# Splitting the recurrence's x1 tiles by column halves, with the second half's block borders half a block later

### What does this kernel compute?

```python
x = x + _L0_conv_ref(_ln_c(x), w_qkv, w_out, b_out, g)
t = _to_tokens(x)
t = t + _L0_ffn_ref(_ln_t(t), W, V, gamma, beta)
x = _from_tokens(t, x)
# inside _L0_ffn_ref: Wx = batch-normalised (t @ W.T), Vt = V.T
def step(yt, wx_t):
    yt = jax.nn.sigmoid(wx_t + yt @ Vt)
    return (yt, yt)
y0 = jnp.zeros((B, H))
_, ys = jax.lax.scan(step, y0, jnp.swapaxes(Wx, 0, 1))
```

### What was edited?

The x1 scratch, the two x1 tiles and their semaphores exist once per column half. Half 0 keeps its block borders; block k of half 1 holds the steps from 32 before to 32 after the beginning of block k of half 0, and its first block wraps around to the segment's last 32 steps. SyncE stores and reloads each half by itself: half 1 in the middle of a block of half 0, half 0 at its end, 8 DMAs each, with a wait for landing between stores and reload. The first 32 and last 32 steps of half 1 go out in DMAs of 32 steps (rows of 128 bytes in place of 256). In the first stage, each chunk of the second eight images is written to the scratch in 3 DMAs in place of 2. The `x1_st` waits count 48 for a chunk.

```diff
-    x1_s = nc.dram_tensor("x1_scratch", (NB, C, COLS, T), F32).ap()
+
+
+    x1_s = [nc.dram_tensor(f"x1_scratch{c}", (NB, C, CC, T), F32).ap() for c in range(2)]
...
-        x1_in = [sem(f"x1_in{p}") for p in range(2)]
-        out_st = [sem(f"out_st{p}") for p in range(2)]
+        x1_in = [[sem(f"x1_in{c}{p}") for p in range(2)] for c in range(2)]
+        out_st = [[sem(f"out_st{c}{p}") for p in range(2)] for c in range(2)]
...
-        x1_t = [sb("x1_t0", [C, COLS, T])]
+        x1_t = [[sb("x1_t00", [C, CC, T]), None], [sb("x1_t10", [C, CC, T]), None]]
         if COLS * T < 10240:
             sb("gap", [C, 10240 - COLS * T])
-        x1_t.append(sb("x1_t1", [C, COLS, T]))
+        for c in range(2):
+            x1_t[c][1] = sb(f"x1_t{c}1", [C, CC, T])
...
-        out_v = out.rearrange("b c (j k t) -> k c b j t", k=NB, t=T)
+        out_v = out.rearrange("b c (j n) -> c b j n", n=SEG)
...
-        def load_x1(sp, blk, p):
-            sp.dma_start(x1_t[p][:], x1_s[bass.ds(blk, 1)].rearrange("o c s t -> (o c) s t")).then_inc(x1_in[p], 16)
+        def load_x1(sp, c, blk, p):
+            sp.dma_start(x1_t[c][p][:], x1_s[c][bass.ds(blk, 1)].rearrange("o c s t -> (o c) s t")).then_inc(x1_in[c][p], 16)
+
+        def place(c, p, g):
+
+            if c == 0:
+                return p, g
+            return (p, g + NG // 2) if g < NG // 2 else (1 - p, g - NG // 2)
 
         def scan_dma(sp):
             def load_r(blk, p):
@@ -325,37 +335,72 @@
             load_r(NB - 1, 1)
             sweeps = sp.value_load(n_sweeps[0:1, 0:1], min_val=1, max_val=J)
             with sp.Fori(0, sweeps) as w:
-                def loads(blk, p, used, stored):
-
+                start, turns = w * SWEEP + WARM, w * (NB // 2)
+
+                def loads_r(blk, p, used):
                     if used is not None:
                         for c in range(2):
                             sp.wait_ge(th_ok[c], used)
                             settle(sp)
                     load_r(blk, p)
-                    if stored is not None:
-                        sp.wait_ge(out_st[p], stored)
-                        settle(sp)
-                    load_x1(sp, blk, p)
-
-                def store(blk, p):
-                    for c in range(2):
-                        sp.wait_ge(slot_free[c], w * SWEEP + blk * NG + NG + RING)
-                        settle(sp)
-                    src = x1_t[p][:].rearrange("c (b j) t -> c b j t", j=J)
-                    for b in range(B):
-                        sp.dma_start(out_v[bass.ds(blk, 1), :, b].rearrange("o c j t -> (o c) j t"), src[:, b]).then_inc(out_st[p], 16)
-
-                stores = w * (NB // 2)
-                loads(0, 0, None, None)
-                loads(1, 1, w * SWEEP + WARM, None)
-                with sp.Fori(0, (NB - 2) // 2) as k:
-                    for p in range(2):
-                        store(2 * k + p, p)
-                        loads(2 * k + 2 + p, p, w * SWEEP + WARM + (2 * k + p + 1) * NG, (stores + k + 1) * 16 * B)
+
+                def store(c, p, until, lo, hi, n):
+
+                    sp.wait_ge(slot_free[c], w * SWEEP + RING + until)
+                    settle(sp)
+                    src = x1_t[c][p][:].rearrange("c (b j) t -> c b j t", j=J)
+                    for b in range(B // 2):
+                        sp.dma_start(out_v[:, c * (B // 2) + b, :, bass.ds(n, hi - lo)], src[:, b, :, lo:hi]).then_inc(out_st[c][p], 16)
+
+                def reload(c, blk, p, stored):
+                    sp.wait_ge(out_st[c][p], stored * 16 * (B // 2))
+                    settle(sp)
+                    load_x1(sp, c, blk, p)
+
+                def late_block(k, p):
+
+                    store(1, p, k * NG + NG // 2, 0, T, k * T - T // 2)
+
+                def early_block(k, p):
+                    store(0, p, k * NG + NG, 0, T, k * T)
+
+                late_stored = w * (NB // 2 + 1)
+                loads_r(0, 0, None)
+                load_x1(sp, 0, 0, 0)
+                loads_r(1, 1, w * SWEEP + WARM)
+                load_x1(sp, 0, 1, 1)
+                load_x1(sp, 1, 1, 1)
+                store(1, 0, NG // 2, T // 2, T, 0)
+                reload(1, 2, 0, late_stored + 1)
+                early_block(0, 0)
+                loads_r(2, 0, start + NG)
+                reload(0, 2, 0, turns + 1)
+                with sp.Fori(0, NB // 2 - 2) as k:
+                    late_block(2 * k + 1, 1)
+                    reload(1, 2 * k + 3, 1, turns + k + 1)
+                    early_block(2 * k + 1, 1)
+                    loads_r(2 * k + 3, 1, start + (2 * k + 2) * NG)
+                    reload(0, 2 * k + 3, 1, turns + k + 1)
+                    late_block(2 * k + 2, 0)
+                    reload(1, 2 * k + 4, 0, late_stored + k + 2)
+                    early_block(2 * k + 2, 0)
+                    loads_r(2 * k + 4, 0, start + (2 * k + 3) * NG)
+                    reload(0, 2 * k + 4, 0, turns + k + 2)
+                late_block(NB - 3, 1)
+                reload(1, NB - 1, 1, turns + NB // 2 - 1)
+                early_block(NB - 3, 1)
+                loads_r(NB - 1, 1, start + (NB - 2) * NG)
+                reload(0, NB - 1, 1, turns + NB // 2 - 1)
+                late_block(NB - 2, 0)
+                reload(1, 0, 0, late_stored + NB // 2)
+                early_block(NB - 2, 0)
+                late_block(NB - 1, 1)
+                early_block(NB - 1, 1)
+                store(1, 0, NB * NG, 0, T // 2, SEG - T // 2)
                 for p in range(2):
-                    store(NB - 2 + p, p)
-                for p in range(2):
-                    sp.wait_ge(out_st[p], (stores + NB // 2) * 16 * B)
+                    sp.wait_ge(out_st[0][p], (turns + NB // 2) * 16 * (B // 2))
+                    settle(sp)
+                    sp.wait_ge(out_st[1][p], ((late_stored + NB // 2 + 1) if p == 0 else (turns + NB // 2)) * 16 * (B // 2))
                     settle(sp)
 
         def scan_tensor(pe):
...
-                    if g in (0, n) and c == 0:
-                        dve.wait_ge(x1_in[q], 16 * (loaded if q == p else loaded + 1 - p))
+                    tile, h = place(c, q, h)
+                    if c == 0 and g in (0, n):
+                        dve.wait_ge(x1_in[0][q], 16 * (loaded if q == p else loaded + 1 - p))
+                    elif c == 1 and h == 0:
+                        dve.wait_ge(x1_in[1][tile], 16 * loaded)
                     dve.wait_ge(r_ps[c], group + g + 1)
                     if not isinstance(group, int) or group + g > 1:
                         dve.wait_ge(z_done[c], group + g - 1)
                     dve.tensor_tensor(th_t[c][:, g % 2].rearrange("p u (x q) -> p u x q", x=XP),
-                                      x1_t[q][:, c * CC:(c + 1) * CC, h * GS:(h + 1) * GS].rearrange("p (q x) u -> p u x q", x=XP),
+                                      x1_t[c][tile][:, :, h * GS:(h + 1) * GS].rearrange("p (q x) u -> p u x q", x=XP),
                                       r_b[c][:, 0:GS * CC].rearrange("p (u x q) -> p u x q", u=GS, x=XP),
                                       ALU.mult).then_inc(th_ok[c], 1)
...
-                        dst = x1_t[p][:, c * CC:(c + 1) * CC, g * GS:(g + 1) * GS].rearrange("p (q x) u -> p q x u", x=XP)
+                        tile, h = place(c, p, g)
+                        dst = x1_t[c][tile][:, :, h * GS:(h + 1) * GS].rearrange("p (q x) u -> p q x u", x=XP)
                         pool.tensor_tensor(dst, dst, y[c][:, g % RING, :, :].rearrange("p u (x q) -> p q x u", x=XP),
                                            ALU.add).then_inc(slot_free[c], 1)
...
-            def store_x1(b, c):
-                nb = ST // T
-                src = x1o[:, c % 4, :].rearrange("c (s k t) -> c k s t", k=nb, t=T)
-                for k in range(nb):
-                    sp.dma_start(x1_s[c % IPM * nb + k, :, bass.ds(b * J + SG * (c // IPM), SG), :], src[:, k]).then_inc(x1_st[c % 4], 16)
+            def store_x1(half, b, c):
+                cols = bass.ds(b * J + (SG * (c // IPM) - half * CC), SG)
+                src = x1o[:, c % 4, :].rearrange("c (s n) -> c s n", n=ST)
+                blk, done = c % IPM * 2, x1_st[c % 4]
+                if half == 0:
+                    for k in range(2):
+                        sp.dma_start(x1_s[0][blk + k, :, cols, :], src[:, :, k * T:(k + 1) * T]).then_inc(done, 16)
+                    sp.sem_inc(done, 16)
+                else:
+                    sp.dma_start(x1_s[1][blk, :, cols, T // 2:T], src[:, :, 0:T // 2]).then_inc(done, 16)
+                    sp.dma_start(x1_s[1][blk + 1, :, cols, :], src[:, :, T // 2:T // 2 + T]).then_inc(done, 16)
+                    sp.dma_start(x1_s[1][(blk + 2) % NB, :, cols, 0:T // 2], src[:, :, T // 2 + T:ST]).then_inc(done, 16)
...
-                        store_x1(*of(b, s - A2 - 1))
+                        store_x1(halves[s >= D + 1], *of(b, s - A2 - 1))
...
-            image(0, NC)
-            image(1, NC)
```

(38 more changed lines are left out.)

### What does the profiler show before the change?

One profiled execution on the slowest core, in us unless ns is written; L12 is line 12 of the kernel. 1 busy time (PEld: TensorE's weight loads), 2 busy tenths in 40 slices (PEclk: granted clock), 3 DMA queues, 4 the chain that ended last, 5 costly groups with the idle time before them and its releaser, 6 DMA issues. The chain is left out here.

```text
span 5049.9 us, 147380 instructions
## 1 busy us (share of the span) xinstructions
PE 4850.0 (96%) x38766; PEld 4491.2 (89%) x38766; DVE 4028.0 (80%) x13465; ACT 3900.6 (77%) x10328; POOL 3787.5 (75%) x5133
## 2 busy tenths in 40 slices
PE   7999999999999999999999999999986999999996
PEld 6799999999999999999999999899876999999996
DVE  7899999999999999999999999999964444444442
ACT  5788888888888888888888888888874666666664
POOL 6688887888887878888887888888762666666764
PEclk9999999999999999999999999999998999999998
DMA  2355555555555545555554555555475689888897
GB/s 59 94 147 149 143 146 143 145 145 146 144 147 143 148 142 146 146 142 149 143 148 141 147 144 147 143 146 149 134 199 223 167 243 262 211 240 243 248 244 158
DMA packets 1692439, 821.25 MB, mean 163 GB/s; under 512 B 1095328, under 2 KB 1623584, under 8 KB 1689936
## 3 DMA queue, kind: packets, MB, share of 16 engines
q1 hardware_dynamic: 1690528, 816.80, 57.5%
q10 hardware_dynamic: 1584, 0.79, 0.1%
HBM read 413.17 MB, written 270.01 MB: 135 GB/s over the span
## 5 line engine op out<-in xcount | busy, mean ns | idle before, releaser
L502 POOL TENSOR_TENSOR x_t<-x_t,y 128x512 f32<-128x512 f32 x512 | 769.3, 1527 | 425.4 <-ACT y L436 425.4
L436 ACT ACTIVATE y<-bank,zbias 128x128 f32<-128x128 f32 x2112 | 776.9, 368 | 387.7 <-PE bank L402 255.5
L458 DVE TENSOR_TENSOR th_t<-x_t,bank 128x512 f32<-128x512 f32 x528 | 528.6, 1042 | 645.0 <-PE bank L373 563.8
L402 PE MATMUL bank<-y,VT 128*128 128x128 f32 x4216 | 869.2, 289 | 11.0 <-issue 10.3
L380 PE MATMUL bank<-th_t,WzT 128*128 128x128 f32 x4224 | 805.2, 277 | 13.0 <-DVE th_t L458 12.8
L662 PEld LDWEIGHTS bank<-WqT,xh 128*128 128x128 f32 x4096 | 538.7, 192 | 245.3 <-issue 245.3
L402 PEld LDWEIGHTS bank<-y,VT 128*128 128x128 f32 x4216 | 671.6, 189 | 59.7 <-issue 13.2
L787 ACT ACTIVATE thT<-bank,srstd 128x128 f32<-128x128 f32 x1920 | 548.6, 369 | 191.2 <-POOL srstd L878 190.9
L805 ACT ACTIVATE onT<-bank,orstd 128x128 f32<-128x128 f32 x1920 | 548.9, 369 | 135.9 <-POOL orstd L897 135.3
L380 PEld LDWEIGHTS bank<-th_t,WzT 128*128 128x128 f32 x4224 | 635.5, 193 | 20.3 <-DVE th_t L458 20.2
L919 POOL TENSOR_TENSOR rstd<-veps,minus_half 128x4 f32<-128x4 f32 x512 | 531.4, 1038 | 76.2 <-POOL veps L915 1.2
(11 more groups left out here) (150 smaller groups left out, 11285.5 us busy)
## 6 DMA issues: line engine op xcount, KB each, us to landing
xin<-in_x SPq DMA_DIRECT2D x512, 256.0 KB, 2.9
qin<-q_image SPq DMA_DIRECT2D x512, 256.0 KB, 2.7
x2in<-in_x SPq DMA_DIRECT2D x512, 256.0 KB, 2.9
x_scratch<-x1o SPq DMA_DIRECT2D x1024, 128.0 KB, 2.1
out<-x_t SPq DMA_DIRECT2D x256, 512.0 KB, 6.6
r_t<-r_scratch SPq DMA_DIRECT2D x51, 32.0 KB, 2.1
r_scratch<-rS SPq DMA_DIRECT2D x3, 256.0 KB, 20.9
r_scratch<-rS ACTq DMA_DIRECT2D x3, 256.0 KB, 21.5
```

The costliest lines, as they stand in the source:

```text
L402: pe.matmul(z_b[c][g % 2][:, u * CC:(u + 1) * CC], VT[:], last, start=False, stop=(u == GS - 1), skip_group_check=True).then_inc(pre_ps[c], 1)
L436: act.activation(y[c][:, g % RING, u, :], z_b[c][g % 2][:, u * CC:(u + 1) * CC], ACT.Sigmoid, bias=zbias[:]).then_inc(y_sb[c], 1)
L458: dve.tensor_tensor(th_t[c][:, g % 2].rearrange("p u (x q) -> p u x q", x=XP), x1_t[q][:, c * CC:(c + 1) * CC, h * GS:(h + 1) * GS].rearra ...
L502: pool.tensor_tensor(dst, dst, y[c][:, g % RING, :, :].rearrange("p u (x q) -> p q x u", x=XP), ALU.add).then_inc(slot_free[c], 1)
```

### How fast was the old version?

| what | value |
|---|---|
| time, median of 3 | 5049.28 us |
| profiled execution: its span | 5049.9 us |
| first stage and what joins it to the recurrence | 0 to about 3833 us |
| recurrence with its warm-up | about 3833 to 5006 us |
| last stores | about 5006 to 5050 us |
| TensorE busy, whole span | 4850.0 us (96%) |
| DMA stores to the output | 256 of 512 KB |

### What happened to the run time?

New time over old: 1.0040, so close to no change.

The changed kernel takes 5066.91 us (median of 4, 5065.44 to 5069.22) against 5047.28 us before (median of 4, 5040.75 to 5052.09): the ratio is 1.0040, 95% interval 1.0027 to 1.0053. It is slower. The forecast was 5035 us, with a range of 5025 to 5051. The profiled execution after has a span of 5065.7 us, that of before 5049.9 us. The kernel before was measured again beside each later run; the ratios given there refer to those times.

What follows compares the result with a forecast made beforehand. The prediction took TensorE to be close to the limit in the recurrence, held up by the tile's store-and-reload turn. From 5049 us it took off 12 us of waits and 2 us at the end: about 5035 us, range 5025 to 5051.

Steps and rivals of the forecast that it cites:

- 10.3 us is issue, with which the change has nothing to do: In the recurrence, 10.3 us of TensorE's waiting is for issue and was taken as untouched by the change.
- About 12 us of TensorE's waits for th_t go: In the recurrence, TensorE waits 12.8 us in 29 waits for th_t; earlier reloads were to remove about 12 us.
- VectorE's 77.0 us: At the turn of the tile, VectorE waits 77.0 us in 13 waits for reloads; TensorE feels only part.
- each half's data would come 25 to 30 us earlier in its turn: At the tile's turn, each half starts its turn when done, so its data arrives some 25 to 30 us earlier.
- the size forecast (14 us): Over the whole kernel, the gain forecast: 12 us of TensorE's waits plus 2 us at the end.
- The queue's turn takes 72 us and sets the pace: DMA queue with two landing waits takes 72 us per block, not 68.6, giving about 5062 us; slower outcome's chance 0.12.
- I take 2 us at the end: After the last add, eight of 16 DMAs carry half the bytes; 0 to 6 of 36.88 us go, 2 taken.

### Why was the prediction wrong?

The main cause of the outcome: the half-block shift puts the reload of half 1 in flight at the moment when TensorE's loop branches back, once per two blocks. The instruction packet that the branch needs then starts some 3 us late. TensorE stands for 4.82 us on average in place of 1.71 at six branches (the profile calls these waits "issue": nothing that it shows releases them), and gets the lower level of its clock for several us afterwards. With nothing changed but that this reload is issued about 6 us later, behind the wait for half 0's block end, the kernel took 5035.89 us in place of 5066.91, the six waits fell to 1.49 us on average, and the clock stayed whole. The other way round, the kernel before with one more load in flight at the branch took 5083.08 us in place of 5048.03, with waits of 4.65 us on average.

In sizes: a turn of two blocks takes 146.0 us in the changed kernel and 140.4 us with the reload moved. Of these 5.6 us, 3.3 are the longer wait; the stretch at the lower clock accounts for an estimated 2.3, by 36 matmuls on average in place of 55 in the 6.8 us behind the wait.

The Trainium skill's page "Runtime: NRT & Kernel Launch", section "Instruction fetch mechanics", says that code is fetched by DMA in blocks of 16 KiB, and that a branch taken out of the present window stops the engine until the target has been fetched. The traces agree: one packet of 0.02 MB of the instruction queue at each branch, and a wait of 1.4 to 2.1 us in the kernel before even with no data packet beside it. The Trainium skill's page "DMA: Bandwidth & Descriptors", section "Queues, rings and completion order", says that a DMA engine takes its queues in turn and changes only between packets, which may hold many descriptors. That fits an instruction packet that waits behind data, but no run here shows what makes up one such packet; shortening the rows from 32 KB to 4 KB left 4.25 of the 4.82 us.

Point by point:

- "10.3 us is issue, with which the change has nothing to do." This is the step that failed. Issue waits were taken as a fixed cost of TensorE's own program. They go with a transfer on the same DMA engines: 10.3 us before, 28.9 us after. The forecast asked whether the reload would be early enough for its reader, not what else it would delay, and it put the clock at nothing.
- "About 12 us of TensorE's waits for th_t go." They didn't: 12.8 us before, 11.0 us after, and 11.7 us in the faster kernel with the reload moved, although VectorE no longer waits for any reload there. In the changed kernel 18 of its 24 waits, 0.9 us per border, stand at the nine block borders without a branch, where the matmul with r, VectorE's product (1.03 us) and the next matmul follow one another; the chain shows that product in its path at all nine. The reload was one releaser among two. VectorE's 77.0 us were slack of VectorE, hardly TensorE's time. That each half's data would come 25 to 30 us earlier in its turn was right: the reload is issued 25.1 us behind the first store in place of 41.75, and half a load lands some 10 us sooner. It was worth little to TensorE.
- A gain of nearly the size forecast (14 us) was there nevertheless, 12 us with the reload moved (5035.89 against 5048.03), but that the sizes agree is luck. The kernel split by halves without the shift took 5037.94 us, so the split alone has 10 of these 12 us. In the two profiles, whose spans differ by 15.6 us, 7.3 us lie in the recurrence (1168.3 against 1175.6 us), 1.7 in the last stores, and 6.7 ahead of the recurrence. Of the 7.3 us, only 1.1 are waits for `th_t`; 1.4 are issue waits, and an estimated 3 are two stretches at the lower clock that the kernel before has behind two of its six branches (43 matmuls in place of 55 in 6.8 us). The 6.7 us weren't forecast, and that the split brings them isn't shown: VectorE's last `rS` operation ahead of the recurrence starts at 3809.2 us in the kernel before and at 3799.4 to 3802.8 in the four profiled kernels with the split, but at 3803.2 in the kernel before with an extra store, which isn't split. What moves it stays open.
- "The queue's turn takes 72 us and sets the pace", the way named to a slower time: not so. With a DMA share of 0.95 the kernel with the reload moved runs its blocks in 70.2 us, and VectorE never waits for a reload. The slower outcome had another cause than the one named.
- "I take 2 us at the end": 1.7 us measured.

### What carries over to other kernels?

The issue wait at this loop's branch went with a small transfer that is held up by the data: before moving a DMA, look at what else is under way at each engine's branches, above all at those of the engine that sets the pace. A reload that is early enough for its reader may still be at the wrong moment; here about 6 us in its issue were worth 31 us in the whole. And a wait that names one releaser can have a second one right behind it: taking away VectorE's 77.0 us of waits for loads freed hardly 2 us of TensorE's waits for VectorE.

### What did the runs show of the hardware that was not expected?

- A transfer in flight lengthens the wait at TensorE's branch from 1.4 to 2.1 us to about 4 us and more, be it a load with 32 KB rows (4.0 to 5.3 us in the changed kernel, 3.8 to 5.5 in the kernel before with an extra load), a load with 4 KB rows (4.0 to 5.1) or a store with 256-byte rows (4.5 to 4.9).
- TensorE's granted clock falls to 0.58 in the 6.8 us after an idle wait of 5.34 us, and is whole again in the 6.8 us after those; with waits of at most 1.56 us, in the kernel with the reload moved, it was 1.00 over the whole recurrence. In the kernel before it fell to 0.75 in the 6.8 us behind waits of 2.05 and 1.71 us, and not behind one of 2.09 us.
- A store of 2 MB in rows of 256 bytes, added to the kernel before at seven block ends, cost 41 us (5087.52 against 5046.78), a load of 4 MB in 32 KB rows 35 us (5083.08 against 5048.03); in the profiles the recurrence alone is 37.1 and 33.0 us longer.
